# Attention with layer norm on one core: two projections and two context splits change their place in the order of work

## The edit

The query pieces of pair 1, for an image that is not the first, were made at unit 58 of the image before and at unit 2. They now stand at units 2 and 4 of their own image; the two key pieces move from units 52 and 54 to 54 and 58. The scores of pair 1 wait for the second query piece only at their eighth unit, where it is first read. GpSimd splits the context of output tiles 0 and 1 at units 57 and 59 of the image that made it, and no longer both at unit 0 of the next. The number of instructions of each kind stays.

```diff
+NEEDS = {0: (0, 1, 2), HALF // (2 * GRID): (3,)}
-SPLIT_UNITS = [0, 0, 3, 5, 9, 13, 15]
+SPLIT_UNITS = [-3, -1, 3, 5, 9, 13, 15]
-GAPS = {2: [out(0)] + pieces(1, (3,)), 4: [out(1)], 8: ...
+GAPS = {2: [out(0)] + pieces(1, (2,)), 4: [out(1)] + pieces(1, (3,)), 8: ...
...
-        44: pieces(4, (0,)), 48: pieces(4, (1, 2)), 52: pieces(4, (3,)) + pieces(5, (0,)), 54: pieces(5, (1,)),
-        58: pieces(5, (2,))}
+        44: pieces(4, (0,)), 48: pieces(4, (1, 2)), 52: pieces(4, (3,)), 54: pieces(5, (0,)), 58: pieces(5, (1,))}
...
+EARLY = [j for j in range(4) if ("piece", PAIRS + 1, j) in SEQUENCE]
-PROLOGUE = [...] + pieces(5, (0, 1, 2)) + [("bv_wo", 0)]
+PROLOGUE = [...] + pieces(5, EARLY) + [("bv_wo", 0)]
...
             def scores(im, u):
-                if v == 0:
-                    of = pro if im.first and u == 0 else im
+                if v in NEEDS:
+                    of = im if p else pro if im.first else Image(im.b - 1, first=im.b == 1)
                     for bank in range(BANKS):
-                        mine = pieces(PAIRS if of is pro else p, (3,) if p == 1 else range(4))
+                        mine = pieces(p or PAIRS, [j for j in NEEDS[v] if p != 1 or j not in EARLY])
                         mine = [of.use(use) + 1 for use in mine if bank_of(use) == bank]
                         if mine:
                             pe.wait_ge(bank_free[bank], max(mine))
-                        elif p == 1:
+                        elif p == 1 and v == 0:
                             pe.wait_ge(bank_free[bank], im.start(bank))
...
                 for t in range(FULL):
                     if SPLIT_UNITS[t] == u and not im.first:
                         split_context(im, ("out", t))
+                    if SPLIT_UNITS[t] == u - UNITS and not im.last:
+                        split_context(Image(im.b + 1), ("out", t))
```

More of the change, by code:

```diff
@@ L72, in out @@
     return ("out", t)
-GAPS = {2: [out(0)] + pieces(1, (3,)), 4: [out(1)], 8: [out(2)] + pieces(2, (0,)), 12: [out(3)] + pieces(2, (1,)),
+GAPS = {2: [out(0)] + pieces(1, (2,)), 4: [out(1)] + pieces(1, (3,)), 8: [out(2)] + pieces(2, (0,)), 12: [out(3)] + pieces(2, (1,)),
         14: [out(4)] + pieces(2, (2,)), 18: [out(5)] + pieces(2, (3,)), 22: [out(6)] + pieces(3, (0,)), 24: pieces(3, (2, 1)),
         28: pieces(3, (3,)), 32: [value(0), value(1)], 34: [value(2)], 38: [value(3), value(4)], 42: [value(5), value(6)],
-        44: pieces(4, (0,)), 48: pieces(4, (1, 2)), 52: pieces(4, (3,)) + pieces(5, (0,)), 54: pieces(5, (1,)),
-        58: pieces(5, (2,))}
+        44: pieces(4, (0,)), 48: pieces(4, (1, 2)), 52: pieces(4, (3,)), 54: pieces(5, (0,)), 58: pieces(5, (1,))}
 SEQUENCE = [item for u in sorted(GAPS) for item in GAPS[u]]
@@ L87 @@
 BANK = {item: n % 2 for n, item in enumerate(SEQUENCE)}
-PROLOGUE = [("first_xt", t) for t in range(NT)] + pieces(4) + [value(t) for t in range(NT)] + pieces(5, (0, 1, 2)) + [("bv_wo", 0)]
+EARLY = [j for j in range(4) if ("piece", PAIRS + 1, j) in SEQUENCE]
+PROLOGUE = [("first_xt", t) for t in range(NT)] + pieces(4) + [value(t) for t in range(NT)] + pieces(5, EARLY) + [("bv_wo", 0)]
 PROLOGUE_STEPS = {-6: [value(0), value(1), value(2)], -4: [value(3), value(4), value(5)],
-                  -2: [value(6), value(7)] + pieces(5, (0, 1, 2)) + [("bv_wo", 0)]}
+                  -2: [value(6), value(7)] + pieces(5, EARLY) + [("bv_wo", 0)]}
 def bank_of(item):
```

## What the kernel has to compute

```python
# x: (16, 30, 30, 512) float32; 8 heads of 64; S = 900 tokens an image
q, k, v = proj(wq, bq), proj(wk, bk), proj(wv, bv)
scores = einsum('bhqd,bhkd->bhqk', q, k) / sqrt(64)
scores = scores + spatial_bias[|dh| + |dw|]        # by grid distance of the two tokens
ctx = einsum('bhqk,bhkd->bhqd', softmax(scores), v)
resid = (ctx @ wo + bo) + x
out = layernorm(resid) * gamma + beta
```

## The kernel as it stood

| | |
|---|---|
| median of 3 runs | 3052.43 us (3050.78 to 3055.47) |
| profiled execution | 3046.97 us, span 3045.2 us, granted clock 0.992 |
| busy: TensorE, weight load, VectorE, ScalarE, GpSimd | 96%, 67%, 85%, 88%, 63% |
| bias and minimum, L1035, VectorE | x1920, 622 ns each, and 83 ns for the read-out |
| transpose, L1052, VectorE | x960, 1173 ns each |
| exponential, L862, ScalarE | x1920, 663 ns each, and 190 ns for the read-out |
| scaling, L878, ScalarE | x1920, 661 ns each; 67.4 us idle before it, until GpSimd's weight L1191 |

### Profiler output for the unedited kernel

How to read it: one execution, slowest core, us unless ns; L and a number is a source line. 1 busy time by engine, 2 the same in 40 slices (tenths; PEclk the granted TensorE clock), 3 DMA queues, 4 the chain that set the end, 5 groups by cost and what they waited for, 6 DMA issues and landing times.

```text
span 3045.2 us, 110658 instructions
## 1 busy us (share of the span) xinstructions
PE 2924.2 (96%) x44224; PEld 2038.4 (67%) x44224; DVE 2593.9 (85%) x5520; ACT 2690.0 (88%) x6825; POOL 1919.3 (63%) x5138
## 2 busy tenths in 40 slices
PE   8899999999999999999999999999999999999986
PEld 5566667766666666766667676666666666666654
DVE  3888889798898988989798897988989888897996
ACT  4998998989889898998989989898898989989894
POOL 1457657576665766657576575766657666575753
PEclk9999999999999999999999999999999999999998
DMA  7222413224232232423324133242322324132220
GB/s 225 71 79 78 115 57 101 84 80 104 67 94 84 84 98 76 99 69 97 85 73 115 60 98 87 77 104 66 97 80 84 98 76 103 65 99 83 77 68 27
DMA packets 431051, 265.00 MB, mean 87 GB/s; under 512 B 236949, under 2 KB 368021, under 8 KB 430413
## 3 DMA queue, kind: packets, MB, share of 16 engines
q1 hardware_dynamic: 283302, 126.03, 16.3%
q10 hardware_dynamic: 147232, 131.88, 14.0%
HBM read 194.40 MB, written 63.57 MB: 85 GB/s over the span
## 4 chain that ended last, share of the span: by engine, by line
PE 65%; ACT 15%; POOL 11%; DVE 5%; issue 4%; ACTq 1%; DMA 0%; DVEq 0%; POOLq 0%; SPq 0%
PE s_ps L734 17%; PE pv_ps L752 17%; PE r_ps L654 14%; PE r_ps L669 10%; ACT prob L862 7%; PE r_ps L695 7%; ACT prob L878 6%; POOL ctx_split L1204 3%; DVE prob L1035 2%; POOL other L1174 2%; DVE prob_t L1052 2%; POOL weight L1191 2%; POOL tokens L1240 1%; POOL ctx_split L1202 1%; POOL lead L1180 1%
## 5 line engine op out<-in xcount | busy, mean ns | idle before, releaser
L1035 DVE CUSTOM_DVE_ANT_0 prob<-s_ps,window 128x450 f32<-128x450 f32 x1920 | 1122.7, 622 | 347.4 <-PE s_ps L734 274.9
L862 ACT ACTIVATE prob<-prob,own 128x450 f32<-128x450 f32 x1920 | 1265.8, 663 | 143.5 <-DVE own L1035 130.9
L878 ACT ACTIVATE prob<-prob,weight 128x450 f32<-128x450 f32 x1920 | 1173.7, 661 | 67.4 <-POOL weight L1191 67.4
L1052 DVE STREAM_TRANSPOSE prob_t<-prob 128x960 f32<-128x960 f32 x960 | 1126.0, 1173 | 0.3 <-ACT prob L878 0.2
L734 PE MATMUL s_ps<-k_sb,q_sb 64*32 64x450 f32 x15360 | 850.1, 546 | 62.4 <-DVE own L1035 61.6
L752 PEld LDWEIGHTS pv_ps<-prob_t,values 64*64 64x64 f32 x23040 | 727.9, 133 | 142.0 <-DVE prob_t L1052 81.7
L752 PE MATMUL pv_ps<-prob_t,values 64*64 64x150 f32 x23040 | 781.4, 289 | 0.2
L654 PE MATMUL r_ps<-xt,w_sb 128*128 128x450 f32 x3072 | 678.1, 372 | 9.8 <-ACT prob_t L835 4.5
L654 PEld LDWEIGHTS r_ps<-xt,w_sb 128*128 128x128 f32 x3072 | 571.8, 189 | 146.8 <-issue 83.0
L1186 POOL TENSOR_TENSOR lead<-lead,other 128x4 f32<-128x4 f32 x480 | 118.7, 247 | 725.8 <-ACT lead L870 695.1
L1191 POOL TENSOR_TENSOR weight<-lead,minus_one 128x4 f32<-128x4 f32 x480 | 500.7, 1043 | 37.7
(11 more groups left out here) (74 smaller groups left out, 1497.8 us busy)
## 6 DMA issues: line engine op xcount, KB each, us to landing
w_sb<-w_split ACTq DMA_DIRECT2D x126, 512.0 KB, 3.7
values<-v_dram ACTq DMA_DIRECT2D x256, 240.0 KB, 3.1
tokens<-in_x SPq DMA_DIRECT2D x109, 256.0 KB, 4.0
tokens<-in_x SPq DMA_DIRECT2D x420, 64.0 KB, 2.9
out<-tokens SPq DMA_DIRECT2D x105, 256.0 KB, 2.1
v_dram<-stage SPq DMA_DIRECT2D x75, 256.0 KB, 2.1
v_dram<-ctx_sb SPq DMA_DIRECT2D x15, 256.0 KB, 2.5
v_dram<-ctx_sb SPq DMA_DIRECT2D x15, 132.0 KB
```

What stands on the lines that cost most here:

```text
L862: nc.scalar.activation(prob[:, im.unit(u) % RING, head, 0:HALF], prob[:, im.unit(u) % RING, head, 0:HALF], ACT.Exp, scale=-1.0, bias=own[: ...
L878: nc.scalar.activation(prob[:, im.unit(u) % RING, head, 0:HALF], prob[:, im.unit(u) % RING, head, 0:HALF], ACT.Copy, scale=weight[:, s, c: ...
L1035: nc.vector.tensor_tensor_reduce(prob[:, im.unit(u) % RING, head, 0:HALF], s_ps[:, u % 2, head, 0:HALF], window[:, w0:w0 + HALF // GRID, : ...
L1052: nc.vector.transpose(out=prob_t[:, g % 2, v % PER_GROUP, :, :].rearrange("p h k -> p (h k)"), in_=prob[:, im.unit(u) % RING, :, :].rearra ...
```

## Timing with the edit

New time over old: 0.9846, so faster.

The kernel with the change takes 3003.85 us (3002.11 to 3006.89) against 3051.93 us: ratio 0.9846, 95% interval 0.9834 to 0.9859, so 48 us are won. In a second measurement it took 3002.13 us against 3052.24 us, ratio 0.9836 (0.9822 to 0.9851).

What follows compares the result with a forecast made beforehand. TensorE was taken to bound the kernel, losing 77.9 us at 15 image boundaries. Split waits 16.3 plus score waits 41 minus light steps 18 gave 39 us saved, 3052 to 3013 us, expected between 2993 and 3040.

Steps and rivals of the forecast that it cites:

- That late weights make VectorE turn late: At image boundaries, both splits in one GpSimd unit delay ScalarE's weights; VectorE frees its ring late, TensorE waits up to 1.52 us.
- What bounds the kernel, and that the wait for the split goes: TensorE bounds the kernel, busy 96% of the span; its 15 waits for the first output tile's split, 16.3 us, go wholly.
- 41 us of the 61.6 us of waits for scores, expected from the moved splits: At the 15 image boundaries, two thirds of TensorE's 61.6 us waiting for VectorE's minimum of the scores go: 41 us.
- Why something is left: Only two thirds of the 61.6 us go, since the third split still stands in unit 3 beside a bias add.
- 18 us charged for the light steps: Units 52 and 54: two steps of about 4.4 us against VectorE's 5.2 us; 1.2 us new waiting a boundary, 18 us.
- The sum: Over the whole span: 16.3 + 41 - 18 = 39 us saved, 3052 - 39 = 3013 us.
- The other side: Light steps 52 to 58 held at 5.2 us, late query pieces: 6 us a boundary lost, 3064 us; slower 0.08.

## Looking back

### Why the prediction was right, and which of its terms were not

The main cause of the measured 48 us: in unit 0 of every image but the first GpSimd made two context splits of 1.9 us each, on top of its other work, and so was late with everything it hands on. TensorE waited for the first split itself (16.3 us in all). VectorE waited for scores that came late by that (0.97 us at the boundary read) and for the reciprocal deviation of the layer norm (1.00 and 0.61 us there, 24.3 us in all). The next scores stand behind these in VectorE's program, so it was late with them, and TensorE waited for room for its scores (45 us at the boundaries). Moved to units 57 and 59, the splits lie in time in which GpSimd was idle. TensorE's idle time of these two kinds fell from 77.9 to 30.1 us, 47.8 us less, and the time by 48.1 us.

Two runs bear this out. With the splits moved and nothing else, 36.0 us were won on the chip where the whole change won 50.1 us, and 40 us in another measurement; VectorE's three gaps, 2.58 us together, are gone there, and the time from one image to the next fell from 184.5 to 182.0 us, by 2.5 us. With the whole change and 4.28 us of useless GpSimd work put back into unit 0 the time was 3050.1 us, all of the gain lost, though no output tile waited for that work, and VectorE waited 59.8 us for GpSimd's part of the residual and the layer norm. How the 2.5 us divide between the direct wait and the layer norm is only read from the timeline.

**That late weights make VectorE turn late.** This step failed, though the move that it argued for was right. The prediction led from GpSimd's backlog over the weights to ScalarE, from there to VectorE's transposes and so to TensorE. ScalarE did wait for the weights, 67.4 us, but VectorE's transposes waited only 0.2 us for ScalarE in the whole span before, so that these waits did not reach VectorE. GpSimd's lateness reached VectorE through the layer norm and the late first output tile instead.

**What bounds the kernel, and that the wait for the split goes.** Right. TensorE is busy 98% of the span after, for almost the same busy time, and the 16.3 us went to nothing.

**41 us of the 61.6 us of waits for scores, expected from the moved splits.** Over-sized: 31.5 us went, and 16 us of them with the splits alone (61.6 to 45.5 us). All 61.6 us were put at the boundaries. Read by windows, the first 240 us and the last 145 us of the span before hold 16 of the 59 waits, with 4.2 and 12.4 us; that leaves 45 us at the boundaries, where 15 us are left now, 1.00 us at each, so two thirds did go there. The page gives the sum over the span; where the waits lie has to be asked.

**Why something is left.** The prediction put it on the third split, which still stands in unit 3. The trace after does not bear that out: ScalarE does wait 0.75 us for a weight there, but VectorE shows no idle time from then to the wait of TensorE at unit 8. In that stretch VectorE is full: beside scores and transposes it adds the residual and finds the mean and variance for two output tiles and finishes one. That the remaining 1.00 us is VectorE's own load is read from the timeline; no run tested it.

**18 us charged for the light steps.** Wrong in sign. The prediction compared 4.4 us of TensorE's work in a step with 5.2 us of VectorE's and made the difference a wait. VectorE's figure was too high: its terms add up to 5.1 us, and its timeline has a unit every 2.42 us, 4.8 us a step, as rows of 0.63 us start 0.55 us apart. The trace shows no such wait, only one run of scores 0.16 us longer, about 2 us over 15 boundaries. The scores have two buffers, and a heavier step with a context stands behind the light ones, so that VectorE may run a step behind without TensorE noticing. And what looked like a cost was a gain: behind the double step of unit 52 VectorE had starved for 2.08 us, and since it is full later in the boundary, part of the time lost there was not made up. Given its scores earlier, it keeps TensorE waiting 0.92 us less at unit 8. Beside the splits alone the whole change took 14.1 us less on one chip and 7 us less in another measurement; about 10 us are these shorter boundaries, and some is the clock, which fell at more boundaries with the splits alone.

**The sum.** 39 us were predicted, 48 us measured. The splits were put at 57 us and gave 36 us (40 in another measurement); the pieces were put at minus 18 us and gave plus 14 us (7 by the other). The two errors offset each other in part, so that the sum was better than its terms is luck.

**The other side.** The fear was that late query pieces make scores wait. That did not happen: the first scores of the second pair (unit 15) do stand behind the wait of 1.00 us, but VectorE's minimum ends it, and ScalarE was done with the second query piece 3.6 us before that wait began. But the place is tight. With the useless GpSimd work in unit 0, TensorE waited 30.5 us for ScalarE to clear the bank of the first query piece before the second at unit 4.

**The two parts together.** The pieces without the splits won only 4 us (3046.89 us), since TensorE reached the first output tile earlier and waited there for an unmoved split, 40.0 us instead of 16.3 us. Apart they won 36 and 4 us, together 50 us: what the pieces gain shows only once the splits are out of the way.

### What to carry to other kernels

An engine at 63% of the span can set the end in one stretch: look for the place where it shows no idle time while its consumers wait, and move work that nobody needs yet from there into its idle time before. A late engine hands on several results; ask of each of its consumers how long it waited, as the longest wait (here ScalarE's 67.4 us) need not be the one that reaches the end. When a stretch has a full engine, idle gaps of that engine just before the stretch can be lost for good (here 2.1 us less of them made each boundary 0.6 to 0.7 us shorter), so a producer's double step ahead of it can be worth splitting even if the producer is the bottleneck. Test parts of a change alone and together, since the wait that one part removes may only show once the other has moved.

### What the hardware showed that was not expected

A wait can cost TensorE more than its length, and the same wait need not. With the pieces moved alone it waited 2.73 us for the split; in the 2 us behind that wait the granted clock was 0.50, that is 1.2 instead of 2.4 GHz, and the 12 matmuls of the output tile took 4.37 us instead of 3.07 us. At three other boundaries of that run, behind the same wait, the clock stayed at 1.00 and the tile took 3.04 us. With the useless GpSimd work a wait of 1.94 us was followed by a clock of 0.64 and 0.57 in the next two stretches and 4.26 us for a piece, and at six later boundaries by a clock of 1.00 in the stretches read and 2.73 us. Even 1.52 us can do it: before the change the clock fell behind that wait at two of the 15 boundaries (0.63 and 0.50 in the 2 us behind it), with the splits alone at one boundary in one execution and at three in another; elsewhere the scores behind it took their usual 0.99 us. So the length of the wait does not settle it.

What a fall costs depends on what comes after it. From the first value tile of one image to that of the next it was 183.5 us with a fall instead of 182.0 us without, with the splits alone. Before the change it was 185.0 and 185.1 us instead of 184.5, since there a wait of 0.7 us for scores went away in exchange. With the useless GpSimd work, where VectorE was late anyway, it cost nothing: 184.4 us with the fall, 184.4 us or more without.

The Trainium skill, page "TensorE: Matmul & The Clock Gate", Part 1, says of the clock gate that "the default state is throttled, and activity releases the throttle"; the trace of the pieces moved alone agrees, with 0.50 granted just behind the wait, TensorE busy from there on, and 1.00 in the stretch from 4.2 us after it.
